# Graph attention in gather form: one-hots laid out column by column, and the sums' way out of PSUM moved to ScalarE and GpSimd

**Profile.** How to read it: one execution, slowest core, us unless ns; L and a number is a source line. 1 busy time by engine, 2 the same in 40 slices (tenths; PEclk the granted TensorE clock), 3 DMA queues, 4 the chain that set the end, 5 groups by cost and what they waited for, 6 DMA issues and landing times.

```text
span 1709.3 us, 56067 instructions
## 1 busy us (share of the span) xinstructions
PE 1482.0 (87%) x19964; PEld 1425.5 (83%) x19965; DVE 1469.3 (86%) x2980; ACT 1265.3 (74%) x1844; POOL 1016.7 (59%) x764
## 2 busy tenths in 40 slices
PE   4873988888888988888769999999999999999990
PEld 3652878888788878887759999999999999999990
DVE  6988998898988998898158999999999999999987
ACT  2341665565666666665559999999999999999984
POOL 6230776777777776777725555555555555555551
PEclk8566999999999999999979999999999999999995
DMA  5673899999999999999897777777777777777732
GB/s 155 225 276 132 312 370 337 336 346 366 348 352 343 341 367 339 357 339 344 333 302 257 238 238 241 244 238 239 239 243 242 237 240 240 243 239 237 240 113 56
DMA packets 159451, 465.03 MB, mean 272 GB/s; under 512 B 36994, under 2 KB 59266, under 8 KB 152244
## 3 DMA queue, kind: packets, MB, share of 16 engines
q1 hardware_dynamic: 123572, 301.16, 54.1%
q0 software_dynamic: 35840, 163.36, 23.9%
HBM read 271.21 MB, written 209.73 MB: 281 GB/s over the span
## 4 chain that ended last, share of the span: by engine, by line
PE 80%; DVE 8%; issue 6%; DMA 2%; SPq 2%; ACT 1%; POOL 0%; DVEq 0%; POOLq 0%; ACTq 0%
PE two_a L1131 14%; PE two_b L1131 13%; PE meta L1193 12%; PE sum_bank L1193 12%; PE two_a L1214 7%; PE two_b L1214 7%; PE one_d L1204 3%; PE one_c L1204 3%; PE meta L1149 2%; PE one_d L1160 2%; DMA work<-kv_table 1%; PE sum_bank L1113 1%; SPq L825 1%; DVE acc L1614 1%; DVE cols_work L1315 1%
## 5 line engine op out<-in xcount | busy, mean ns | idle before, releaser
L698 POOL TENSOR_TENSOR work<-work 128x768 f32<-128x768 f32 x236 | 450.8, 1910 | 357.4 <-ACT work L939 357.4
L635 POOL DMA_INDIRECT sorted_rows<-work x448 | 501.3, 1119 | 215.2 <-issue 215.2
L948 ACT ACTIVATE work<-work 128x1024 f32<-128x1024 bf16 x236 | 500.8, 2122 | 0.0
L1131 PE MATMUL two_a<-work 128*128 128x192 bf16 x2688 | 268.5, 251 | 86.8 <-issue 84.3
L903 ACT ACTIVATE work<-two_a 128x768 f32<-128x768 f32 x224 | 181.5, 810 | 187.0 <-PE two_a L1131 186.2
L1131 PEld LDWEIGHTS two_a<-work 128*128 128x128 f16 x2688 | 220.0, 100 | 107.5 <-issue 89.0
L1131 PE MATMUL two_b<-work 128*128 128x192 bf16 x2688 | 267.5, 251 | 0.0
L1193 PE MATMUL meta<-work 128*128 128x100 f32 x1888 | 236.1, 278 | 0.8 <-DVE acc L1548 0.8
L1193 PE MATMUL sum_bank<-work 128*128 128x100 f32 x1888 | 235.2, 278 | 0.0
L1579 DVE TENSOR_REDUCE work<-work 128x32 f32<-128x768 f32 x236 | 225.0, 953 | 8.2
L1131 PEld LDWEIGHTS two_b<-work 128*128 128x128 f16 x2688 | 225.9, 100 | 6.8
(11 more groups left out here) (229 smaller groups left out, 2211.8 us busy)
## 6 DMA issues: line engine op xcount, KB each, us to landing
work<-sorted_rows SPq DMA_DIRECT2D x472, 392.0 KB, 3.5
work<-sorted_local SPq DMA_DIRECT2D x56, 1024.0 KB
sorted_rows<-pad_rows SPq DMA_DIRECT2D x49, 392.0 KB, 4.5
work<-kv_table SPq DMA_DIRECT2D x112, 144.0 KB
sorted_rows<-work POOLq DMA_INDIRECT x448
kv_table<-work SPq DMA_DIRECT2D x12, 576.0 KB, 3.4
work<-in_x SPq DMA_DIRECT2D x12, 192.0 KB, 3.8
sorted_local<-work SPq DMA_DIRECT2D x56, 8.0 KB
```

The costliest lines, as they stand in the source:

```text
L635: pool.indirect_dma_start(out=rows_dram, out_offset=bass.IndirectOffsetOnAxis(ap=place_now[:, p, u, b:b + 1], axis=0), in_=payload[:, p, u ...
L698: pool.tensor_tensor(now[:, :, 0:D].rearrange("p c (h f) -> p c h f", h=HEADS), blk[:, k, :, :, D:2 * D].rearrange("p m c (h f) -> p (m c) ...
L948: act.activation(hot_f[:, k % HOTF], hot[:, k % HOTS].rearrange("p n c -> p c n"), ACT.Copy).then_inc(hotf_made[k % PSEM], 1)
L1131: mm = pe.matmul(to, picked[:, u % 2, k * P:(k + 1) * P], window[:, u, :, n, :], start=(n == 0), stop=(n == 2))
```

**Timings so far.**

| | before |
|---|---|
| time, median of 3 runs (lowest to highest) | 1706.58 us (1704.21 to 1707.38) |
| span of the profiled execution | 1709.3 us |
| busy over the span: PE / DVE / ACT / POOL | 1482.0 / 1469.3 / 1265.3 / 1016.7 us |
| busy in 1000 to 1100 us (gather): PE / DVE / ACT / POOL | 100.00 / 90.81 / 97.90 / 57.57 us |
| granted TensorE clock in that stretch | 1.00 |
| gather, VectorE, one add of sums (128x100), two a pair | 253 ns |
| gather, VectorE, clip of the scores (128x32) | 174 ns |
| gather, VectorE, one-hots of a pair (128x1024 bf16) | 686 ns |

**Reference program.**

```python
def setup_inputs():                       # cut
    x   = normal(6250, 96)                # f32
    src = randint(200000, 0..6249)        # the node that asks and receives
    dst = (6250 * uniform(200000) ** 2)   # the node that is looked at; edges come sorted by dst
    qW, kW, vW = normal(96, 96) / sqrt(96)

def _L0_gnn_ref(embeds, qW, kW, vW, rows, cols):      # rows = src, cols = dst
    q = (embeds[rows] @ qW).reshape(e, HEADS, dh)     # HEADS = 4, dh = 24
    k = (embeds[cols] @ kW).reshape(e, HEADS, dh)
    v = (embeds[cols] @ vW).reshape(e, HEADS, dh)
    scores = jnp.clip(jnp.einsum('ehd,ehd->eh', q, k), -10.0, 10.0)
    exp_s = jnp.exp(scores)
    norms = jax.ops.segment_sum(exp_s, rows, num_segments=nvar)[rows]
    w = exp_s / (norms + 1e-08)
    res = jax.ops.segment_sum(w[:, :, None] * v, rows, num_segments=nvar).reshape(nvar, d)
    return embeds + res
out = layernorm(x + _L0_gnn_ref(x, qW, kW, vW, src, dst))
```

**Patch.** The tags are written twice side by side (TWIN = 2), and the one-hots lie as [column, node] instead of [node, column], so that a column's 128 values are contiguous for the transposes and for the copy to f32; the comparison runs over columns, node pairs and twins. The sums of a pair, 128x200 in PSUM, are copied by ScalarE into a ring of two buffers in SBUF (`kept`); GpSimd adds the two halves to their tiles and clips the scores. VectorE keeps the one-hots, the product with the keys and the reduction. TensorE's sums wait for the copy of the pair two before in place of its add.

```diff
@@ -42,6 +42,7 @@
 BLK = 4
 PAIR = 2
 CH = BLK * PAIR
+TWIN = 2
 SBI = 8
 HOTS = 4
 HOTF = 8
@@ -139,7 +140,7 @@
         node_col = sb("node_col", [P, 1], F32)
         far_col = sb("far_col", [P, 1], F32)
         node_row = sb("node_row", [P, P, HC], F16)
-        node1_row = sb("node1_row", [P, P, CH], BF16)
+        node1_row = sb("node1_row", [P, P], BF16)
         tile_row = sb("tile_row", [P, NB, HC], F16)
         ch_row = sb("ch_row", [P, NCH, HC], F16)
         run_row = sb("run_row", [P, RUNS], F16)
@@ -168,7 +169,7 @@
         flag_i = sb("flag_i", [1, 1], I32)
 
 
-        WORK = 28360
+        WORK = 28760
         work = sb("work", [P, WORK], F32)
         top = [0]
 
@@ -281,14 +282,15 @@
         assert at <= 3 * EIT
 
         blk, at = share(0, [SBI, PAIR, BLK, WROW], F32)
-        tags, at = share(at, [SBI, CH], BF16)
-        hot, at = share(at, [HOTS, P, CH], BF16)
+        tags, at = share(at, [SBI, CH, TWIN], BF16)
+        hot, at = share(at, [HOTS, CH, P], BF16)
         hot_f, at = share(at, [HOTF, CH, P], F32)
         hot_T, at = share(at, [2, CH, P], BF16)
         qk, at = share(at, [CH, D], F32)
         score, at = share(at, [SBI, CH * HEADS], F32)
         clipped, at = share(at, [SBI, CH, HEADS], F32)
         msg, at = share(at, [MSGS, CH, AW], F32)
+        kept, at = share(at, [2, PAIR, AW], F32)
 
         sq_all, at = share(0, [NT, D], F32)
         inv, at = share(at, [NT, HEADS], F32)
@@ -405,7 +407,7 @@
         exp_made = sems("exp_made", PSEM)
         msg_made = sems("msg_made", PSEM)
         sum_made = sems("sum_made", PSEM)
-        half_made = sems("half_made", PSEM)
+        kept_made = sems("kept_made", PSEM)
         acc_made = sems("acc_made", PSEM)
         stat_made = sem("stat_made")
         divided = sem("divided")
@@ -475,6 +477,15 @@
         def pair_done(eng, by, k, back, at):
             if (i := k // PSEM + 1 - back * P2) in at:
                 eng.wait_ge(by[k % PSEM], at[i])
+
+        def added(eng, k, back, at, half=0):
+
+            if (i := PAIR * (k // PSEM + 1 - back * P2) - half) in at:
+                eng.wait_ge(acc_made[k % PSEM], at[i])
+
+        def kept_free(eng, k, back, at, slots):
+
+            added(eng, *((k - slots, back) if k >= slots else (k - slots + SBI, back + 1)), at)
 
         def ring_free(eng, by, k, back, at, slots):
 
@@ -576,7 +587,7 @@
                     (group_h, [[0, LO], [1, HG]], 0, 0), (low_row, [[1, LO], [0, HG * COLS]], 0, 0),
                     (high_row, [[LO, HI], [0, HG * COLS]], 0, 0),
                     (node_col[:], [[0, 1]], 0, 1), (node_row[:], [[1, P], [0, HC]], 0, 0),
-                    (node1_row[:], [[1, P], [0, CH]], 1, 0), (tile_row[:], [[1, NB], [0, HC]], 0, 0),
+                    (node1_row[:], [[1, P]], 1, 0), (tile_row[:], [[1, NB], [0, HC]], 0, 0),
                     (ch_row[:], [[1, NCH], [0, HC]], 0, 0), (run_row[:], [[1, RUNS]], 0, 0),
                     (blk_row[:], [[1, NBLK]], 0, 0)):
                 pool.iota(held, pattern, base=start, channel_multiplier=by,
@@ -688,9 +699,33 @@
                     for p in range(2):
                         slow(pool.snap(i * 2 + p), p)
 
+            tiles = [pool.alloc_register(f"tile{k}") for k in range(PER_J)]
+            tiles_of(pool, tiles, 0, LA, 0)
+
             def weigh(j, drain=False):
-                at_j = counts(pool, j, P2, 1 - P2)
+                at_j, added_j = counts(pool, j, P2, -P2), counts(pool, j, PAIR * P2, -PAIR * P2)
                 for s in range(SBI):
+                    if at := lagged(s, 4, j, drain):
+                        k, back = at
+                        pair_done(pool, score_made, k, back, at_j)
+                        pool.sem_inc(pool_turn, 1)
+                        pool.tensor_scalar(clipped[:, k].rearrange("p c h -> p (c h)"), score[:, k], -CLIP, CLIP,
+                                           ALU.max, ALU.min).then_inc(clip_made[k % PSEM], 1)
+                    if at := lagged(s, LA, j, drain):
+                        k, back = at
+                        pair_done(pool, kept_made, k, back, at_j)
+                        kept_free(pool, k, back, added_j, 1)
+                        for m in range(PAIR):
+                            if m:
+                                added(pool, k, back, added_j, 1)
+                            tile = pool.snap(tiles[PAIR * s + m], min_val=0, max_val=NT)
+                            now = acc[:, bass.ds(tile, 1), :].rearrange("p a d -> p (a d)")
+                            pool.tensor_tensor(now, now, kept[:, k % 2, m, :], ALU.add
+                                               ).then_inc(acc_made[k % PSEM], 1)
+                    if s == 1:
+                        tiles_of(pool, tiles, j, LA, 1)
+                    elif s == SBI // 2 + 1 and not drain:
+                        tiles_of(pool, tiles, plus(pool, j, 1), LA, 0)
                     if at := lagged(s, 4, j, drain):
                         k, back = at
                         pair_done(pool, exp_made, k, back, at_j)
@@ -924,14 +959,20 @@
             all_moved(act)
 
             def attend(j, drain=False):
-                at_j = counts(act, j, P2, -P2)
+                at_j, added_j = counts(act, j, P2, -P2), counts(act, j, PAIR * P2, -PAIR * P2)
                 loaded = counts(act, j, 16 * PAIR, 16 * PAIR)
                 for s in range(SBI):
+                    if at := lagged(s, LA, j, drain):
+                        k, back = at
+                        pair_done(act, sum_made, k, back, at_j)
+                        kept_free(act, k, back, added_j, 2)
+                        act.activation(kept[:, k % 2], sums[k % 2], ACT.Copy).then_inc(kept_made[k % PSEM], 1)
                     if at := lagged(s, 0, j, drain):
                         k, back = at
                         act.wait_ge(blk_in[k], loaded[16 * PAIR])
-                        act.activation(tags[:, k, :].rearrange("p (m c) -> p m c", m=PAIR), blk[:, k, :, :, TAG],
-                                       ACT.Copy).then_inc(tag_made[k % PSEM], 1)
+                        act.activation(tags[:, k].rearrange("p (m c) i -> p m c i", m=PAIR),
+                                       blk[:, k, :, :, TAG].unsqueeze(3).to_broadcast([P, PAIR, BLK, TWIN]), ACT.Copy
+                                       ).then_inc(tag_made[k % PSEM], 1)
                     if at := lagged(s, 4, j, drain):
                         k, back = at
                         pair_done(act, clip_made, k, back, at_j)
@@ -945,7 +986,7 @@
                         act.activation(hot_T[:, k % 2], turned[k % 2], ACT.Copy).then_inc(hotT_made[k % PSEM], 1)
                         pair_done(act, hot_made, k, back, at_j)
                         ring_free(act, sum_made, k, back, at_j, HOTF)
-                        act.activation(hot_f[:, k % HOTF], hot[:, k % HOTS].rearrange("p n c -> p c n"), ACT.Copy
+                        act.activation(hot_f[:, k % HOTF], hot[:, k % HOTS], ACT.Copy
                                        ).then_inc(hotf_made[k % PSEM], 1)
 
             second_phase(act, attend)
@@ -1187,7 +1228,7 @@
                         k, back = at
                         pair_done(pe, hotf_made, k, back, at_j)
                         pair_done(pe, msg_made, k, back, at_j)
-                        ring_free(pe, acc_made, k, back, at_j, 2)
+                        ring_free(pe, kept_made, k, back, at_j, 2)
                         for m in range(PAIR):
                             for c in range(BLK):
                                 mm = pe.matmul(sums[k % 2][:, m, :], hot_f[:, k % HOTF, m * BLK + c, :],
@@ -1201,7 +1242,7 @@
                         pair_done(pe, hot_made, k, back, at_j)
                         ring_free(pe, hotT_made, k, back, at_j, 2)
                         for c in range(CH):
-                            mm = pe.transpose(turned[k % 2][:, c, :], hot[:, k % HOTS, :, c], ident_b[:])
+                            mm = pe.transpose(turned[k % 2][:, c, :], hot[:, k % HOTS, c, :], ident_b[:])
                         mm.then_inc(turned_made[k % PSEM], 1)
                     if at := lagged(s, LQ, j, drain):
                         k, back = at
@@ -1529,40 +1570,20 @@
             first_phase(dve, emit)
             all_moved(dve)
 
-            tiles = [dve.alloc_register(f"tile{k}") for k in range(PER_J)]
-            tiles_of(dve, tiles, 0, LA, 0)
 
             def attend(j, drain=False):
                 at_j = counts(dve, j, P2, -P2)
 
-                def add(s, m):
-                    if at := lagged(s, LA, j, drain):
-                        k, back = at
-                        if m == 0:
-                            pair_done(dve, sum_made, k, back, at_j)
-                            ring_free(dve, acc_made, k, back, at_j, 1)
-                        else:
-                            pair_done(dve, half_made, k, back, at_j)
```

(24 more changed lines are left out.)

**After the run.** Change in run time: -0.49%.

The changed kernel took 1701.55 us (median of 9 runs, 1696.94 to 1704.11) against 1706.85 us for the kernel before beside it: a ratio of 0.9951, 95% interval 0.9937 to 0.9964. So it is faster by 0.5%, about 8 us by the ratio. The two medians lie closer together, 5.3 us, and the profiled spans, 1709.3 and 1701.5 us, lie 7.8 us apart.

What follows compares the result with a forecast made beforehand. TensorE was taken to bound the gather stage at 3.35 us a pair over 236 pairs, with ScalarE nearly as full. 1706.6 - 12 (transposes) - 0 = 1694 us, expected between 1684 and 1706.

Steps and rivals of the forecast that it cites:

- TensorE sets the pace at 3.35 us a pair, and the layout takes 0.05 us off it: Gather stage, TensorE: contiguous one-hots cut eight transposes from 0.50 to 0.45 us, 12 us over 236 pairs.
- ScalarE's copy of the one-hots gets cheaper by more than the copy of the sums costs: Gather stage, ScalarE: extra PSUM copy costs 0.35 us, one-hots copy falls from 2.12 us; about 3.3 to 2.6 a pair.
- GpSimd stays under 3.3 us, at 3.1: Gather stage, GpSimd: products 1.91 us, two adds at 0.33, clip 0.20, waits about 0.3, making 3.1 us a pair.
- VectorE sheds 0.69 us: Gather stage, VectorE: it loses 0.69 us of work, which lies off the path.
- The drain changes by less than 1 us: Drain of the gather stage: it gains or loses under 1 us, counted as 0 in the sum.
- The way to a slower kernel, GpSimd at 3.5 us a pair: Gather stage: GpSimd's small operations and handoffs cost 1.6 us, not 1.2, and set the cycle; about 1742 us; slower 0.15.

**Why the prediction was right, and where steps of it were wrong.**

The main cause: the changed kernel is faster because the one-hots' columns are contiguous, so the load of the transposes on TensorE, which sets the pace, went from 148 to 102 ns and eight transposes from 0.50 to 0.45 us. It is less fast than that gives because GpSimd, with the adds and the clip, needs 3.32 us a pair and became the slowest engine. With only the layout changed the kernel runs at 3.29 us a pair and took 1698.45 us, where the whole change took 1703.54 and the kernel before 1711.12 on the same chip. The forecast was about 1694 us, a gain of 12 us, within 1684 to 1706 us. Measured were 1701.55 us against 1706.85: right in direction and range, but the gain is 5.3 us between the medians and about 8 us by the ratio and by the spans. The 12 us are what the layout gives by itself (0.054 us a pair, 12.7 us over 236 pairs); the part that moved work to GpSimd was taken to be free and was not.

Point by point:

- *TensorE sets the pace at 3.35 us a pair, and the layout takes 0.05 us off it.* Right, and right in size: 0.45 us for eight transposes was forecast and measured, and with only the layout changed the cycle went from 3.347 to 3.293 us. The Trainium skill (SBUF — State Buffer, Specifications (TRN2)) states 16-byte cachelines, with a penalty for each access that crosses to a new line; a step of eight two-byte elements is 16 bytes, so each read meets a new line. By that rule the strided load is the slow one, and the trace agrees: 148 against 102 ns.
- *ScalarE's copy of the one-hots gets cheaper by more than the copy of the sums costs.* Right: 2122 to 1048 ns against 327 ns for the new copy; ScalarE was forecast at 2.6 us a pair and was busy for 2.4. This is what makes the move possible at all: with the move and the old layout the kernel took 1749.47 us against 1714.68, at 3.49 us a pair, with ScalarE busy 492 of 500 us.
- *GpSimd stays under 3.3 us, at 3.1.* This step failed. Its product was priced at 1.91 us, two adds at 0.66, the clip at 0.20 and waits at 0.3. The rate per element that the adds and the clip were said to come from, 1.91 us for 768 elements, gives only 0.25 and 0.08 us; the rest was an allowance. Measured by the distances of the starts: product 1.57 us, two adds 0.93, clip 0.72, together 3.22, and 0.39 us more in each fourth pair for the tile numbers' load into registers, a term that the forecast did not have: 3.32 us on average. The clip took 0.64 us in the gather, about half of it waiting for VectorE; its least in the trace is 0.31 us. Two errors of opposite sign met here, and that is luck: all but the product came to 1.75 us instead of 1.16, and the product, whose 1.91 us before held a wait for VectorE, fell by 0.34 us. Without the register loads the cycle is 3.293 us, and with the clip back on VectorE 3.294; either of them clears GpSimd from the path.
- *VectorE sheds 0.69 us.* Wrong for VectorE, harmless for the time. The two adds and the clip are gone (253 + 253 + 174 = 680 ns of instructions, 0.58 us from start to start), but the one-hots took 1479 ns instead of 686, so that its busy share rose from 91 to 99%. In the trace the one-hots that start during GpSimd's product end 0.54 us after that product's end, so the extra time is waiting inside the instruction; with the register loads left out the same instruction fell into another phase and took 681 ns. The Trainium skill (SBUF — State Buffer, "Who interferes with whom") states that a VectorE instruction with two inputs in SBUF and a GpSimd instruction that reads SBUF contend for a shared port, and that whichever issues first holds it until its end while the other blocks. The traces agree in both orders: before, VectorE came first and the product took 1.93 us, against 1.49 in the same kernel once no one-hots were left; after, GpSimd came first and the one-hots took 1.45 us instead of 0.68. The product of VectorE with one input in PSUM took 0.94 to 0.96 us beside GpSimd's work in both kernels.
- *The drain changes by less than 1 us.* Missed. From the end of the last query product to the start of the norm it took 1668.36 - 1661.02 = 7.3 us before and 1660.52 - 1651.20 = 9.3 us after, 2.0 us more. With only the layout changed it took 7.3 us again, with the clip back on VectorE 7.7, and without the register loads 8.7. Once the queries are done, TensorE's last sums wait for GpSimd's products, which stand behind GpSimd's clip and adds in its program. The timeline of the changed kernel's drain:

```profile
1654.43 0.39 POOL L723 TENSOR_TENSOR acc<-acc,work 128x100 f32 x1
1655.02 0.39 POOL L723 TENSOR_TENSOR acc<-acc,work 128x100 f32 x1 [0.19 <-POOL acc L723]
1655.37 1.48 POOL L733 TENSOR_TENSOR work<-work 128x768 f32<-128x768 f32 x1
1656.92 1.86 PEld L1234 LDWEIGHTS sum_bank<-work 128*128 128x128 f32 x16 [1.03 <-issue]
```

- *The span's 7.8 us,* term by term: 7.0 from the pace, 2.0 given back in the drain; the first sums start 1.2 us earlier (876.44 against 877.65 us), behind a first stage that the change doesn't touch; and the rest, 1.6 us, comes at the stage's start, where TensorE was one pair further on by 900 us (404 instructions from 860 us on against 356). The windows from 885 to 900 us, before and after, show TensorE at a lower mean granted clock in the kernel before, 0.89 against 1.00, behind a gap of 2.38 us there and 2.04 us here:

```profile
885.00:900.00 15.00, 12.62 (x154) 12.45 (x153) 9.78 (x20) 11.37 (x14) 6.20 (x4) 0.89 0.97 332
```

```profile
885.00:900.00 15.00, 12.96 (x189) 12.67 (x187) 10.66 (x13) 8.51 (x19) 10.33 (x17) 1.00 0.95 341
```

What causes this was not tested. The start is uneven from execution to execution: two profiled executions of the kernel with only the layout changed had 332 and 371 instructions from 860 to 900 us. But the four profiled executions that had the new layout and the adds on GpSimd (the whole change twice, once with the clip back on VectorE, once without the register loads) had 391 to 408, more than the kernels that left the adds on VectorE; with the adds on GpSimd and the old layout it had 309. So layout and move together may win up to a pair at the start, but the 2.8 us are not shown to be the change's.
- *The way to a slower kernel, GpSimd at 3.5 us a pair,* was the right mechanism: its condition, 1.6 us for the small operations and handoffs, was even passed (1.75 us), and only the cheaper product held the cycle at 3.32 us, above TensorE's new 3.29 but under its old 3.35. That is the whole margin between a gain and a loss in the pace here.

**What to carry to other kernels.**

When one change both lightens the engine that sets the pace and loads an idle one, price them separately: here the first part is worth 0.8 to 0.9% and the second takes 0.3 to 0.4% back. Price moved instructions by what the receiving engine takes for small ones, including their gaps and the registers they need, and compare the sum with the new pace, not the old. Look whether the price read from the old trace holds a wait for another engine that the change will shift. A busy share near 100% can be waiting inside an instruction: look at where that instruction ends against the other engine's, and trust an experiment that adds work to it over the share.

**What the runs showed of the hardware beyond what was expected.**

- VectorE's comparison of two SBUF operands and GpSimd's operations on SBUF did not run side by side in the stretches shown; the one that started later took longer. In the changed kernel without the reloads of registers, a different phase between the engines took VectorE's one-hots from 1529 to 681 ns (mean over 1000 to 1600 us) with no change to the instruction.
- GpSimd without VectorE's one-hots beside it, in the drain, went from clip to clip in 2.90 us (1651.14 to 1654.04 us) with a clip of 0.32 us; with them it took 3.22 us. So about 0.3 us of its cycle is the wait for VectorE.
- Two dependent adds of 128x100 on GpSimd start 0.58 us apart, of which 0.40 is the add; on VectorE, before, 0.40 and 0.26 us, with the clip between them.
- A load of eight registers on GpSimd leaves a gap of about 0.34 us before the next instruction.
